# Three or four tiles without a gather instead of two, and all chunks written out without loops

**Profile.** The page is one execution under the profiler, slowest core; times in us unless marked ns, Lnnn a source line. Parts: engine busy times, 40 slices in busy tenths (PEclk is TensorE's granted clock), DMA queues, the critical chain, the costliest instruction groups (busy, mean ns, idle before and its releaser), DMA issues.

```text
span 3645.1 us, 89270 instructions
## 1 busy us (share of the span) xinstructions
PE 2414.8 (66%) x14225; PEld 2337.7 (64%) x14225; DVE 1766.9 (48%) x14540; ACT 2107.7 (58%) x16618; POOL 2717.4 (75%) x2887
## 2 busy tenths in 40 slices
PE   5876666666666666666666766666666666766666
PEld 4876666666666666666666666666666666666665
DVE  6554544444544444444444544445444444444443
ACT  5665655555655555555555655555555555655554
POOL 6577777777777777777777777777777777777775
PEclk9555555555555555555555555555555555555555
DMA  7333323233323333322333323333333332333331
GB/s 177 65 63 70 61 60 60 60 70 61 61 60 60 61 70 61 60 60 60 66 63 64 61 61 61 61 70 62 61 61 61 71 62 61 61 61 64 66 64 34
DMA packets 197752, 236.65 MB, mean 65 GB/s; under 512 B 125011, under 2 KB 141378, under 8 KB 189445
## 3 DMA queue, kind: packets, MB, share of 16 engines
q1 hardware_dynamic: 91386, 136.38, 17.2%
q0 software_dynamic: 92128, 94.52, 14.0%
q10 hardware_dynamic: 14058, 4.23, 0.6%
HBM read 224.89 MB, written 9.98 MB: 64 GB/s over the span
## 4 chain that ended last, share of the span: by engine, by line
POOL 68%; issue 23%; DMA 2%; SPq 2%; DVE 1%; PE 1%; POOLq 1%; ACT 0%; DVEq 0%; ACTq 0%
POOL G L484 68%; DMA G<-message_table,idx 1%; SPq L375 1%; POOLq L506 1%; PE ps L1071 1%; DMA W_pair<-W1a 0%; DVEq L868 0%; SPq L370 0%; DMA message_table<-G 0%; POOLq L507 0%; DVE ps L873 0%; PE ps L1117 0%; DVE Z L912 0%; POOLq L515 0%; ACT sq L545 0%
## 5 line engine op out<-in xcount | busy, mean ns | idle before, releaser
L484 POOL DMA_INDIRECT G<-message_table,idx x2829 | 2669.1, 943 | 889.6 <-issue 856.9
L631 ACT COPY ps<-pairs 128x1 f32 x14760 | 1406.2, 152 | 783.1 <-issue 782.7
L1103 PE MATMUL ps<-hot,S 128*65 128x32 f32 x6250 | 794.7, 294 | 1165.4 <-DVE acc L891 1157.0
L1103 PEld LDWEIGHTS ps<-hot,S 128*65 128x65 f32 x6250 | 741.5, 228 | 1235.1 <-DVE S L921 1234.8
L1117 PE MATMUL ps<-W_edge,ea 65*128 65x64 f32 x6250 | 1450.2, 419 | 0.9 <-DVE flag L994 0.5
L1117 PEld LDWEIGHTS ps<-W_edge,ea 65*128 65x128 f32 x6250 | 1402.1, 332 | 1.2 <-DVE flag L994 0.6
L873 DVE TENSOR_REDUCE ps<-pairs 128x1 f32 x10824 | 720.7, 152 | 548.1 <-issue 545.3
L912 DVE TENSOR_TENSOR Z<-G,ps 128x320 f32<-128x320 f32 x615 | 298.8, 486 | 964.3 <-DMA G<-message_table,idx 933.4
L644 ACT ACTIVATE E<-Z,ln_alpha 128x320 f32<-128x320 f32 x625 | 350.8, 561 | 700.0 <-DVE Z L912 504.5
L921 DVE SCALAR_TENSOR_TENSOR S<-E,ps 128x320 f32<-128x320 f32 x625 | 298.5, 478 | 9.6 <-ACT ps L645 9.6
L901 DVE TENSOR_TENSOR hot<-ps,dstl 128x160 f32<-128x160 f32 x625 | 200.0, 320 | 193.3 <-issue 190.0
(11 more groups left out here) (109 smaller groups left out, 784.6 us busy)
## 6 DMA issues: line engine op xcount, KB each, us to landing
ea<-edge_t SPq DMA_DIRECT2D x125, 800.0 KB
G<-message_table SPq DMA_DIRECT2D x5904, 0.2 KB
G<-message_table,idx POOLq DMA_INDIRECT x2829
x_sb<-half_of SPq DMA_DIRECT2D x246, 52.0 KB
hx<-normed SPq DMA_DIRECT2D x125, 25.0 KB
hx<-x SPq DMA_DIRECT2D x125, 25.0 KB
out<-o_st ACTq DMA_DIRECT2D x125, 25.0 KB
idx<-src_t SPq DMA_DIRECT2D x125, 12.5 KB
```

What stands on the lines that cost most here:

```text
L484: pool.indirect_dma_start(dst_rows, None, table, bass.IndirectOffsetOnAxis(idx[par][:, tile:tile + 1], 0)).then_inc(signal, 16)
L631: last = nc.scalar.copy(act_ps[:, k:k + 1], pairs[:, held_at(value, PAIRS_AT, NODES // 2)])
L1103: last = mm(agg_ps, S[:, pq, t, :], hot[:, pq, t, :], start=(t == 0), stop=(t == GT - 1))
```

**Timings so far.**

| engine | busy us | share of the span | instructions |
|---|---|---|---|
| PE (TensorE matmul) | 2414.8 | 66% | 14225 |
| PEld (weight load) | 2337.7 | 64% | 14225 |
| DVE (VectorE) | 1766.9 | 48% | 14540 |
| ACT (ScalarE) | 2107.7 | 58% | 16618 |
| POOL (GpSimd) | 2717.4 | 75% | 2887 |

**Task.**

```python
h = jnp.maximum(_layernorm(x, axis=-1), 0.0)
out = jnp.concatenate([h[src], edge_attr_64], axis=1)
out = jax.nn.selu(out @ W1a + b1a) @ W1b + b1b
summed = jax.ops.segment_sum(out, dst, num_segments=12500)
counts = jax.ops.segment_sum(jnp.ones((400000,)), dst, num_segments=12500)
mean = summed / jnp.maximum(counts, 1.0)[:, None]
g = jnp.concatenate([h, mean, u[batch]], axis=1)      # batch is all zeros
return x + jax.nn.selu(g @ W2a + b2a) @ W2b + b2b
```

**Change tried.** Even chunks now have three tiles without a gather, odd chunks four; 48 rows of the last of them still come by single-row DMAs. VectorE and ScalarE each copy 168 columns for an even chunk and 232 for an odd one, in longer turns; a turn of over 24 columns is cut into runs of at most 24, each with its register loads ahead of it. VectorE's PSUM columns get two buffers. The loops over chunks are written out on every engine, so that chunk numbers are constants. The list of gather indices gets four buffers and is loaded two chunks ahead. On ScalarE the waits for the column lists and for `cols` move from before exp to before the fill. The core of the diff:

```diff
-LEFT_TILES = ((2, 4), (4, 4))
-LEFT = len(LEFT_TILES) * TILE
+LEFT_TILES = (((2, 4), (3, 4), (4, 4)), ((1, 4), (2, 4), (3, 4), (4, 4)))
 ROWS = 48
-ROWS_AT = LEFT - ROWS
-DVE_COLS = range(0, 88)
-ACT_COLS = range(88, ROWS_AT)
-DVE_TURNS = (20, 16, 16, 16, 20)
-ACT_TURNS = (24, 24, 24, 24, 24)
+COLS = [len(tiles) * TILE - ROWS for tiles in LEFT_TILES]
+DVE_TURNS = ((36, 32, 32, 32, 36), (48, 44, 44, 44, 52))
+ACT_TURNS = ((32, 32, 32, 36, 36), (48, 44, 44, 48, 48))
+DVE_COLS = [range(0, sum(turns)) for turns in DVE_TURNS]
+ACT_COLS = [range(sum(turns), n) for turns, n in zip(DVE_TURNS, COLS)]
...
-        idx = [sb(f"idx{b}", [128, CHUNK_TILES], I32) for b in range(2)]
+        idx = [sb(f"idx{b}", [128, CHUNK_TILES], I32) for b in range(4)]
...
-        dve_ps = ps[:, 5, BANK - len(DVE_COLS):BANK]
-        act_ps = ps[:, 3, 0:len(ACT_COLS)]
+        dve_ps = [ps[:, 5, BANK - (b + 1) * DVE_MAX:BANK - b * DVE_MAX] for b in range(2)]
+        act_ps = [ps[:, 3, 0:ACT_MAX]] * 2
...
-            with pool.Fori(0, (CHUNKS - 5) // 2) as i:
-                gather_chunk(i * 2 + 4, 0, i + 3)
-                gather_chunk(i * 2 + 5, 1, i + 3)
-            gather_chunk(CHUNKS - 1, 0, (CHUNKS + 1) // 2)
+                        if (q, t) not in LEFT_TILES[par]:
+                            gather(G[:, s, t * D:(t + 1) * D], P_dram, c % 4, q * GT + t, g_in[s])
+
+            for c in range(2, CHUNKS):
+                gather_chunk(c)
...
-            def fill(par, q):
-                at = sum(ACT_TURNS[:q])
-                for e0, n in runs(ACT_COLS[at:at + ACT_TURNS[q]]):
+            def fill(c, par, q):
+                if q == 0:
+                    act.wait_ge(list_in[par], (c + 1) // 2 * 48)
+                    act.sem_inc(fill_step, 1)
+                    if c >= RAW:
+                        act.wait_ge(cols_ok, c - 1)
+                        act.sem_inc(fill_step, 1)
+                at = sum(ACT_TURNS[par][:q])
+                for e0, n in runs(ACT_COLS[par][at:at + ACT_TURNS[par][q]]):
...
-            with act.Fori(0, (CHUNKS - 3) // 2) as i:
-                turn[0] = i
-                chunk(i * 2 + 2, 0)
-                chunk(i * 2 + 3, 1)
-            chunk(CHUNKS - 1, 0, fills=False)
+            for c in range(2, CHUNKS):
+                chunk(c, c % 2, fills=c + 1 < CHUNKS)
...
             def fill(par, q):
-                at = sum(DVE_TURNS[:q])
-                for e0, n in runs(DVE_COLS[at:at + DVE_TURNS[q]]):
+                at = sum(DVE_TURNS[par][:q])
+                for e0, n in runs(DVE_COLS[par][at:at + DVE_TURNS[par][q]]):
...
-            loop(0, HALF)
-
-            dve.wait_ge(far_ok, 1)
...
-            loop(HALF, (CHUNKS - 3) // 2)
+            for c in range(2, CHUNKS - 1):
+                if c == CHUNKS // 2:
+                    dve.wait_ge(far_ok, 1)
...
+                chunk(c, c % 2, (c - 2) // 2)
```

More of the change, by code:

```diff
@@ L65 @@
 NODE_Y = 128
-LEFT_TILES = ((2, 4), (4, 4))
-LEFT = len(LEFT_TILES) * TILE
+LEFT_TILES = (((2, 4), (3, 4), (4, 4)), ((1, 4), (2, 4), (3, 4), (4, 4)))
 ROWS = 48
-ROWS_AT = LEFT - ROWS
-DVE_COLS = range(0, 88)
-ACT_COLS = range(88, ROWS_AT)
-DVE_TURNS = (20, 16, 16, 16, 20)
-ACT_TURNS = (24, 24, 24, 24, 24)
-assert sum(DVE_TURNS) == len(DVE_COLS) and sum(ACT_TURNS) == len(ACT_COLS)
+COLS = [len(tiles) * TILE - ROWS for tiles in LEFT_TILES]
+COLS_MAX = max(COLS)
+LEFT = COLS_MAX + ROWS
+DVE_TURNS = ((36, 32, 32, 32, 36), (48, 44, 44, 44, 52))
+ACT_TURNS = ((32, 32, 32, 36, 36), (48, 44, 44, 48, 48))
+DVE_COLS = [range(0, sum(turns)) for turns in DVE_TURNS]
+ACT_COLS = [range(sum(turns), n) for turns, n in zip(DVE_TURNS, COLS)]
+assert all(sum(turns) == len(which) for turns, which in zip(ACT_TURNS, ACT_COLS))
+DVE_MAX = max(map(len, DVE_COLS))
+ACT_MAX = max(map(len, ACT_COLS))
 ROUND = 8388608.0
@@ L78 @@
 M = NODES // CHUNKS
-GATHERS = [GT - sum(g == q for g, _ in LEFT_TILES) for q in range(CG)]
-LAST_GATHERS = GATHERS[CG - 1]
+GATHERS = [[GT - sum(g == q for g, _ in tiles) for q in range(CG)] for tiles in LEFT_TILES]
+LAST_GATHERS = [of_group[CG - 1] for of_group in GATHERS]
 assert M * CHUNKS == NODES and M <= 128
@@ L159, in build @@
         spare = (TILES + GROUPS + 3) // 4 * 4
[L160 to L168, removed]
+        half = x_sb[:, spare:spare + 2 * COLS_MAX].rearrange("p (b e) -> p b e", b=2)
+        pair_at = spare + 2 * COLS_MAX
+        pair = [x_sb[0:1, pair_at + b * (COLS_MAX):pair_at + (b + 1) * (COLS_MAX)].bitcast(I32) for b in range(2)]
+        assert COLS_MAX % 8 == 0 and pair_at + 2 * (COLS_MAX) <= NT * D
+        window_at = sq[0:1, :, :, :].rearrange("p b t d -> p (b t d)")[:, 0:8 * CHUNKS].bitcast(I32)
+        scratch = hot[0:CHUNKS, :, :, :].rearrange("p q t w -> p (q t w)")
+        left = scratch[:, 0:LEFT].bitcast(I32)
+        pair_of = left[:, 0:COLS_MAX]
+        row_of = scratch[:, LEFT:LEFT + ROWS].bitcast(I32)
+        whole = Z[0:CHUNKS, :, :].rearrange("p b d -> p (b d)")[:, 0:COLS_MAX]
+        even = whole
+        odd = E[0:CHUNKS, :, :].rearrange("p b d -> p (b d)")[:, 0:COLS_MAX]
         late_mask = x_sb[:, TILES:TILES + GROUPS]
@@ L248, in build @@
         ea_in = [sem(f"ea_in{b}") for b in range(2)]
-        idx_in = [sem(f"idx_in{b}") for b in range(2)]
+        idx_in = [sem(f"idx_in{b}") for b in range(4)]
         raw_in = [sem(f"raw_in{b}") for b in range(len(RAW_TILES))]
@@ L344, in _, with load_idx, gathered @@
         def _(sp):
-            def load_idx(c, par):
-                sp.dma_start(idx[par][:, :], src_t[:, bass.ds(c * CHUNK_TILES, CHUNK_TILES)]).then_inc(idx_in[par], 16)
+            def load_idx(c):
+                if c >= 4:
+                    for signal, count in gathered(c - 4):
+                        sp.wait_ge(signal, count)
+                        sp.sem_inc(rows_step, 1)
+                sp.dma_start(idx[c % 4][:, :], src_t[:, c * CHUNK_TILES:(c + 1) * CHUNK_TILES]).then_inc(idx_in[c % 4], 16)
+            def gathered(c):
+                if c < RAW:
+                    return [(raw_in[j], 16 * RAW_TILES[j]) for j in range(len(RAW_TILES))
+                            if raw_first[j] < (c + 1) * CHUNK_TILES]
+                return [(g_in[c % 2 * CG + CG - 1], c // 2 * (16 * LAST_GATHERS[c % 2]))]
             def load_edges(c, par):
@@ L410, in _, with step @@
                                  ).then_inc(p_out[k % 2], 16)
-            def step(c, par, n, lists, waits=True, next_idx=True, next_lists=True, next_rows=True):
+            def step(c):
+                par = c % 2
+                if c + 2 < CHUNKS:
+                    load_idx(c + 2)
                 sp.wait_ge(z_ok, (c - 1) * CG)
                 load_edges(c, par)
-                if waits:
+                if c >= 4:
                     sp.wait_ge(nd.o, c - 2)
                 load_nodes(c - 2, par, hx_in[par])
-                if next_lists:
-                    if waits:
+                if c + 1 < CHUNKS:
+                    if c >= 3:
                         sp.wait_ge(cols_ok, c - 2)
@@ L422, in step @@
                     load_lists(c + 1, 1 - par)
-                sp.wait_ge(row_list_in[par], lists * 16)
+                sp.wait_ge(row_list_in[par], c // 2 * 16)
                 sp.sem_inc(rows_step, 1)
-                if waits:
-                    sp.wait_ge(zg_ok, c * CG + (LEFT_TILES[-1][0] + 1 - RING))
+                if c >= 4:
+                    sp.wait_ge(zg_ok, c * CG + (LEFT_TILES[par][-1][0] + 1 - RING))
                     sp.sem_inc(rows_step, 1)
                 fetch_rows(par)
[L429 to L434, removed]
-                    load_row_list(c + 2, par)
[L437 to L441, removed]
+                if c + 2 < CHUNKS:
+                    load_row_list(c + 2, par)
+            load_idx(2)
+            load_idx(3)
             sp.wait_ge(h_out, LCHUNKS * 32)
@@ L446, in _ @@
             load_row_list(3, 1)
[L447 to L458, removed]
+            sp.wait_ge(blank_ok, sum(map(len, LEFT_TILES)) + 2)
+            for c in range(2, CHUNKS):
+                step(c)
             for m in (CHUNKS - 2, CHUNKS - 1):
@@ L499, in _, with gather_chunk @@
             pool.wait_ge(p_out[1], 32 * (LCHUNKS // 2))
-            def gather_chunk(c, par, loads, first=False):
-                pool.wait_ge(idx_in[par], loads * 16)
+            def gather_chunk(c):
+                par = c % 2
+                pool.wait_ge(idx_in[c % 4], (c // 4 + 1) * 16)
                 pool.sem_inc(slot_taken, 1)
                 for q in range(CG):
-                    if not first:
+                    if c >= 4:
                         pool.wait_ge(zg_ok, c * CG + (q + 1 - RING))
@@ L616, in _ @@
             for par in range(2):
-                for q, t in LEFT_TILES:
+                for q, t in LEFT_TILES[par]:
                     nc.scalar.copy(G[:, par * CG + q, t * D:(t + 1) * D], zero[:, :].broadcast_to((128, D))).then_inc(blank_ok, 1)
```

(82 more changed lines are left out.)

54 lines of the change are left out of this document (24 added, 30 removed).

**Forecast.** VectorE and its hand-over with ScalarE were to bound the kernel: 24.4 us plus 13.4 and 2.5 less 2.5 gives 37.8 us a chunk; 122 chunks plus about 135 us give 4750 us. Predicted 4700 us, range 4300 to 4950 us.

**Effect.** Change in run time: +15.6%.

With the change the kernel takes 4215.95 us (median of 4 runs, 4213.66 to 4218.41), before it 3647.36 us (median of 4 runs, 3641.35 to 3649.23): the ratio is 1.1562, with a 95% interval of 1.1542 to 1.1582. The change costs 569 us.

The account below looks back on a forecast made before the run.

Parts of the forecast that it names:

- the gathers set the pace before, and that 184 fewer are worth 231 us: GpSimd before the change: 23 gathers of 1.26 us make 28.9 us a chunk; 184 fewer save 231 us if GpSimd stays the limit.
- they would no longer be the limit: Gathers on GpSimd stop limiting; VectorE and its hand-over with ScalarE do. Strongest opposite: both hide behind gathers, about 3420 us; faster 4%.
- A base of 24.4 us a chunk without gathers: First chunks, from Z at 146.94 to Z at 171.31: 24.4 us, including 4.09 us waiting for ScalarE's last turn.
- To 24.4 us the change adds 112 x 0.12 = 13.4 us of fill: VectorE between Z and S: 88 to 200 columns a chunk on average, each 0.12 us, half of it register load.
- 2.5 us more for ScalarE's longer last turn: ScalarE's last turn grows from 24 to 36 or 48 columns, adding about 2.5 us a chunk, estimated from 0.095 us a copy.
- 2.5 us off for waits on TensorE and for overlapped loads: Deduction of 2.5 us a chunk for vanishing TensorE waits and register loads overlapping in turns over 24 columns.
- The ends: Time at the kernel's ends outside the 122 chunk periods, put at about 135 us.
- the sum of 4750 us: Whole kernel: 122 chunks of 37.8 us and about 135 us at the ends give 4750 us.
- Writing out the loops as changing little in the price of a column: VectorE's column price of 0.12 us was expected to change little, since chunk 1 was already outside the loops.

**Why the prediction was wrong.**

The prediction was slower, 4700 us in a range of 4300 to 4950 us; measured are 4215.95 us. The direction and the engines were right, the forecast was 484 us too high and the range missed by 84 us.

**What costs the time.** The main cause is a series of two engines' work, which has to be passed once a chunk. VectorE's own line is 27.5 us a chunk. ScalarE's last turn of columns stands in its queue behind the store of a node tile, and that store waits for VectorE's last operation of the chunk; VectorE then stands still 5.65 us a chunk until those columns are there. Together that is 33.2 us a chunk, where the gathers would need 27 (21.5 gathers of 1.25 us). Moving that store behind the turn, and nothing else, brought the kernel from 4216 to 3693.8 us and VectorE's wait for ScalarE from 670.3 to 168.6 us. The same order was in the kernel before and cost little there, 84.7 us of wait in all, because VectorE waited 933.4 us for gathered rows and ScalarE could finish meanwhile; in an early chunk, where no gather was waited for, the wait was already 4.09 us.

| extra columns copied by | store | us |
|---|---|---|
| none | before the last turn | 3404.2 |
| ScalarE only | before the last turn | 3705.0 |
| VectorE only | before the last turn | 3979.5 |
| both (the change) | before the last turn | 4216.0 |
| both | behind the last turn | 3693.8 |

So the series is not the whole story. With it gone, the kernel is still 1.3% slower than before: a chunk takes 28.9 us, against 28.5 us before (first choice of halves in chunk 2 to that in the last chunk, 127.0 to 3603.9 us). Both engines' own lines, VectorE's 27.5 us and ScalarE's about 28.0 us, lie above the 27 us of the gathers, and each still waits a little for the other. The saved 522 us are thus what lies between the series and these lines, and not the full price of the wait. That the kernel without VectorE's extra columns comes out near it, at 3705 us, does not show the same limit: the store is still ahead of the turn there, and ScalarE's line with it is 29.0 us a chunk.

**That the gathers set the pace before, and that 184 fewer are worth 231 us: right.** With the extra columns left out the kernel took 3404.2 us, 243 us less than before, and about 16 us of that is a shorter wait for index lists (27.9 us before, 11.8 us there).

**That they would no longer be the limit: right.** In the changed kernel GpSimd waits 810.0 us for VectorE to free a slot, and Z for no gathered row in the stretch read.

**A base of 24.4 us a chunk without gathers: a fair reading.** It was one chunk early in the trace, with 4.09 us of waiting for ScalarE's last turn in it.

**"To 24.4 us the change adds 112 x 0.12 = 13.4 us of fill": this is the term that failed.** Fill means the register loads and reductions that make VectorE's columns; the prediction put the 112 columns a chunk that VectorE gains at 0.12 us each. VectorE's reductions and the idle time before them, for which the trace before has this row,

```profile
L873 DVE TENSOR_REDUCE ps<-pairs 128x1 f32 x10824 | 720.7, 152 | 548.1 <-issue 545.3
```

were (720.7 + 548.1) / 123 = 10.3 us a chunk and are (1612.5 + 802.9) / 123 = 19.6 us, so 9.3 us were added, not 13.4. With the loops written out but the old tiles and turns they were (722.1 + 440.6) / 123 = 9.45 us. Against that, the 112 columns added 10.2 us, 0.09 us each, and the other 0.9 us came off with the rest of the change. The 0.12 us came from comparing turns of 16 and 20 columns, each a single run, in which loads and reductions stand one behind the other. In turns of two or more runs a part of each later load passes under the reductions still queued: ahead of a second run of 12 columns only 0.20 us are left, ahead of 20 columns 0.70 us. The average price of a column is 98 ns. The prediction knew of the overlap, but put it, with TensorE's waits, into one deduction of 2.5 us without a row.

**2.5 us more for ScalarE's longer last turn: too much.** The wait went from 4.09 us in the chunk read to 5.65 us on average, 1.6 us more.

**2.5 us off for waits on TensorE and for overlapped loads: too small for both.** The overlap is already inside the 9.3 us. Besides it the balance leaves 2.1 us, of which rows show some 1.5: in the chunk from which the base was read VectorE waited 0.17 + 0.15 + 0.77 = 1.09 us for TensorE ahead of Z and stood idle 0.69 us at the loop's end, and in the two chunks read of the changed kernel together 0.29 us and 0.19 us.

The terms then make 24.4 + 9.3 + 1.6 - 2.1 = 33.2 us instead of 37.8 us, and 4.1 of the 4.6 us between them are the fill. Times 122 the 4.6 us are about 560 us. The ends, 4216 - 122 x 33.2 or about 165 us where the prediction had 135, take 30 us of that back; what is left is the error of the sum of 4750 us.

**Writing out the loops as changing little in the price of a column: right for the time, not for VectorE.** Written out with the old tiles and turns the kernel gained 18 us (ratio 0.9949), and GpSimd's wait for index lists, which have more buffers there, fell by 19.7 us. VectorE's idle time ahead of the reductions and of the one-hot windows fell by 299 us, 2.4 us a chunk, in that kernel. It did not show in the time, because VectorE waited about as much longer for gathers.

**Where the weight lay.** The prediction named VectorE and its hand-over as the limit, but gave nearly all of the growth to the fill and treated the hand-over as a small extra. The base of 24.4 us already held 4.09 us of it. The one-line move of the store shows that most of the loss could have been had back with the fill untouched, and that after it both engines' lines, 27.5 and about 28.0 us, still stand above the gathers.

What stays open: how far both lines could be cut with the store behind the turn, for instance by fewer columns than the 400 a chunk or by a second buffer for ScalarE's PSUM columns; neither was tried.

**What to carry to other kernels.**

Work moved off the bottleneck lands on engines that were idle because they waited, and the order in their queues, harmless as long as they wait, becomes a chain as soon as they do not. Before growing the work of two engines that hand results to each other, follow one round of the hand-over in the timeline: what stands ahead of the shared work in the in-order queue, and what does that wait for? A store there that waits for the other engine's last operation turned two lines of 27.5 and about 28.0 us, which ran at 28.9 us a chunk once the store stood behind the shared work, into 33.2 us.

**What the runs showed of the hardware.**

- A VectorE column addressed through a loaded register costs about 0.10 us (98 ns with runs of 24, 103 ns with runs of 8; in runs of 16 and 20, 117 ns in loops and 107 ns written out). Engine time in the page is not that price: a third of it, 802.9 of 2415.4 us, stands as idle time labelled "issue".
- A register load passes in part under work still queued on its engine. On VectorE, behind 24 reductions a load of 12 registers leaves a gap of 0.20 us, and behind 8 reductions of 61 ns a load of 8 leaves 0.29 us. On ScalarE, behind 8 copies of about 95 ns, next to nothing of a load of 8 is left: 48 copies in six such runs took 4.91 us, twice 24 copies without loads between them 4.58 us.
- A store on ScalarE's queue holds up the register loads behind it as well. In the change, 2.39 us pass from its start (2023.95) to the first copy (2026.34); with the store behind the turn, the first copy follows relu at once (2012.44).
